# Scatters of sorted rows one or two tiles at a time, and the result sums of four tiles in three pieces

### What is the reference?

```python
def reference(x, Wq, Wk, Wv, Wo, router_DE, gating_EDF, up_EDF, down_EFD):   # x is 2 x 2048 x 128
    # attention: 16 query heads on 4 key heads of size 8, keys within 128 tokens on either side
    x = _layernorm(x + attention(x, Wq, Wk, Wv, Wo))
    # mixture of 8 experts, two of them for each token
    probs = softmax(x @ router_DE)
    weights, indices = top_k(probs, 2)
    norm_weights = softmax(weights)
    full_weights = sum(one_hot(indices) * norm_weights)
    down = (silu(x @ gating_EDF) * (x @ up_EDF)) @ down_EFD        # of every expert, F = 256
    return _layernorm(x + sum_over_experts(down * full_weights))
```

### Which lines change?

The order of the same instructions changes on four engines; none is added or taken away.

- POOL, batch 0 of the sort: two tiles a step in steps 17 to 20 become one tile a step in steps 18 to 25. Batch 1: two tiles a step, steps 26 to 29 in place of 25 to 28. Batch 2: two tiles in units 1, 3, 4 and 5 become one tile a unit in units 2 to 9. Batch 3 stays in units 12 to 15, two tiles each.
- DVE, groups of the first half: the 22 operations at the end of unit 26 + 3g become operations 0 to 2 in that unit, 3 to 9 in the next and 10 to 21 in the one after.
- ACT's `normalised` of group g moves from unit 28 + 3g to 30 + 3g, SP's store from unit 31 + 3g to 34 + 3g. The reads stay at 28 + 3g. The store of group 0 now stands ahead of the read of group 2 instead of group 1; those of groups 2 and 3 come after the last unit.

```diff
@@ SP
-                    if k == UNITS + RES_IN + 3 * g + XIN + 2:
+                    if k == UNITS + RES_IN + 3 * g + XIN + 5:
                         results_out(0, g)
@@ POOL, step(s)
-                for m in range(NT // RT_TILES - 1):
-                    j = s - (8 * m + 17)
-                    if 0 <= j < 4:
-                        sort_batch(m, 2 * j, 2 * j + 2)
+                if 18 <= s < 26:
+                    sort_batch(0, s - 18, s - 17)
+                if 26 <= s < 30:
+                    sort_batch(1, 2 * (s - 26), 2 * (s - 26) + 2)
@@ POOL, units
-                j = k - 12
-                if 0 <= j < 4:
-                    sort_batch(NT // RT_TILES - 1, 2 * j, 2 * j + 2)
+                if 2 <= k < 10:
+                    sort_batch(2, k - 2, k - 1)
+                if 12 <= k < 16:
+                    sort_batch(3, 2 * (k - 12), 2 * (k - 12) + 2)
                 if k >= 2:
                     rows_back(k - 2)
@@ ACT, units
-                    if k == UNITS + RES_IN + 3 * g + 5:
+                    if k == UNITS + RES_IN + 3 * g + 7:
                         normalised(0, g)
@@ DVE
-            def combined(b, g):
-                for n in range(CB_OPS):
+            def combined(b, g, first=0, last=CB_OPS):
+                for n in range(first, last):
                     combine_op(4 * b + g, n)
@@ DVE, units
-                    if k == UNITS + RES_IN + 3 * g + 3:
-                        combined(0, g)
+                    for j, (first, last) in enumerate(((0, 3), (3, 10), (10, CB_OPS))):
+                        if k == UNITS + RES_IN + 3 * g + 3 + j:
+                            combined(0, g, first, last)
```

More of the change, by code:

```diff
@@ L515, in _ @@
                         results_in(0, g)
-                    if k == UNITS + RES_IN + 3 * g + XIN + 2:
+                    if k == UNITS + RES_IN + 3 * g + XIN + 5:
                         results_out(0, g)
             for g in range(4):
-                if UNITS + RES_IN + 3 * g + XIN + 2 >= NU:
+                if UNITS + RES_IN + 3 * g + XIN + 5 >= NU:
                     results_out(0, g)
@@ L1114, in _ @@
             for g in range(4):
-                if UNITS + RES_IN + 3 * g + 5 >= NU:
+                if UNITS + RES_IN + 3 * g + 7 >= NU:
                     normalised(0, g)
@@ L1434, in _ @@
                 for g in range(4):
-                    if k == UNITS + RES_IN + 3 * g + 3:
-                        combined(0, g)
+                    for j, (first, last) in enumerate(((0, 3), (3, 10), (10, CB_OPS))):
+                        if k == UNITS + RES_IN + 3 * g + 3 + j:
+                            combined(0, g, first, last)
             hidden_out(NU - 1)
             for g in range(4):
-                if UNITS + RES_IN + 3 * g + 3 >= NU:
-                    combined(0, g)
+                for j, (first, last) in enumerate(((0, 3), (3, 10), (10, CB_OPS))):
+                    if UNITS + RES_IN + 3 * g + 3 + j >= NU:
+                        combined(0, g, first, last)
             for g in range(4):
```

### What does the profiler show before the change?

The page is one execution under the profiler, slowest core; times in us unless marked ns, Lnnn a source line. Parts: engine busy times, 40 slices in busy tenths (PEclk is TensorE's granted clock), DMA queues, the critical chain, the costliest instruction groups (busy, mean ns, idle before and its releaser), DMA issues.

```text
span 727.2 us, 12182 instructions
## 1 busy us (share of the span) xinstructions
PE 527.9 (73%) x3784; PEld 321.3 (44%) x3784; DVE 376.1 (52%) x856; ACT 282.6 (39%) x499; POOL 281.4 (39%) x380
## 2 busy tenths in 40 slices
PE   3699989999878979988638886637673786567700
PEld 2354544545435435445323434526453675455600
DVE  0546665757564745665634734205632246554346
ACT  2036565646542534553314662114321242333312
POOL 2211465353520655520570132854456354333310
PEclk8559898979885887885666998857887798777855
DMA  7342322523324125103020010112112222332141
GB/s 160 44 88 41 72 71 56 117 32 54 108 45 89 39 52 118 19 14 59 1 71 20 17 32 15 53 49 56 44 55 70 62 58 82 88 85 73 38 129 44
DMA packets 77598, 44.00 MB, mean 61 GB/s; under 512 B 40259, under 2 KB 73032, under 8 KB 76769
## 3 DMA queue, kind: packets, MB, share of 16 engines
q1 hardware_dynamic: 70320, 33.81, 21.6%
q0 software_dynamic: 4608, 8.47, 3.7%
q10 hardware_dynamic: 2608, 0.95, 0.7%
HBM read 26.06 MB, written 17.92 MB: 60 GB/s over the span
## 4 chain that ended last, share of the span: by engine, by line
PE 46%; DVE 17%; issue 13%; DMA 6%; another core or an unknown queue 4%; POOL 4%; ACT 4%; SPq 4%; ACTq 0%; POOLq 0%; DVEq 0%
PE pV L760 10%; PE pX L685 4%; PE pX L724 4%; PE pX L949 3%; DVE mp L1278 3%; PE pX L929 2%; PE pX L697 2%; DMA probs<-ys 2%; PE pM L810 2%; PE pX L715 2%; DVE rden L1327 2%; PE pX L931 2%; PE pM L779 2%; PE pX L930 2%
## 5 line engine op out<-in xcount | busy, mean ns | idle before, releaser
L1278 DVE TENSOR_REDUCE mp<-pX 128x4 f32<-128x1024 f32 (+4 forms) x128 | 149.8, 1184 | 96.4 <-PE pX L689 58.3
L1023 ACT ACTIVATE probs<-pX 128x1024 f32<-128x1024 f32 x152 | 153.7, 1024 | 102.7 <-PE pX L715 77.5
L633 POOL DMA_INDIRECT ys<-vx,dest x80 | 77.9, 974 | 117.7 <-ACT vx L1088 95.9
L760 PE MATMUL pV<-probs,vx 128*32 128x512 f32 (+1 forms) x736 | 100.2, 645 | 0.4 <-ACT probs L1021 0.4
L724 PE MATMUL pX<-q,kx 50*128 50x512 f32 x248 | 70.5, 562 | 15.7 <-DVE mp L1278 10.1
L685 PE MATMUL pX<-kx,q 48*128 48x512 f32 (+4 forms) x256 | 69.7, 541 | 14.8 <-DMA q<-q_scr 10.7
L617 POOL DMA_INDIRECT xs<-xr,slot x64 | 63.2, 987 | 18.8 <-issue 18.3
L1386 DVE TENSOR_TENSOR probs<-probs,pX 128x512 f32<-128x512 f32 x40 | 27.5, 686 | 64.0 <-ACT probs L1080 56.2
L949 PE MATMUL pX<-we,probs 128*128 x320 | 49.3, 304 | 14.9 <-issue 7.9
L929 PE MATMUL pX<-we,qh 128*128 x80 | 42.2, 528 | 18.6 <-issue 12.7
L949 PEld LDWEIGHTS pX<-we,probs 128*128 128x128 f32 x320 | 46.1, 221 | 15.9 <-issue 15.9
(11 more groups left out here) (154 smaller groups left out, 848.3 us busy)
## 6 DMA issues: line engine op xcount, KB each, us to landing
q<-q_scr SPq DMA_DIRECT2D x46, 128.0 KB
xt<-xs SPq DMA_DIRECT2D x80, 65.0 KB
xt<-xT SPq DMA_DIRECT2D x8, 512.0 KB, 5.7
probs<-ys SPq DMA_DIRECT2D x16, 256.0 KB
q_scr<-qh SPq DMA_DIRECT2D x32, 64.0 KB
q<-stage SPq DMA_DIRECT2D x128, 2.0 KB
xr<-x SPq DMA_DIRECT2D x8, 256.0 KB, 6.2
raw<-wgu SPq DMA_DIRECT2D x4, 512.0 KB, 6.1
```

The lines of the kernel that those rows point to most:

```text
L633: pool.indirect_dma_start(ys[:, :], bass.IndirectOffsetOnAxis(ap=dest[:, k, h:h + 1], axis=0), ysb[:, k % YOUT, h, :], None, bounds_check= ...
L760: mm = pe.matmul(pV[row:row + 32, cols], vx[:, chunk, pr, :], src[:, pr, cols], start=n == 0, stop=True, skip_group_check=True)
L1023: act.activation(dst, src[:], ACT.Exp).then_inc(exp_done, 1)
L1278: dve.tensor_reduce(mp[:, t % 2, 0, :, i, :], src[:, :, 0:2 * n].rearrange("p r (c v k) -> p r v c k", v=NV, k=32), AX.XY, ALU.max).then_i ...
```

### How long did it take before?

| | |
|---|---|
| median of 3 runs | 730.8 us (722.57 to 731.28) |
| profiled execution | 729.33 us, of which 727.2 us is the span of its instructions |
| mean granted TensorE clock | 0.779 of full |
| busy, share of the span | PE 73%, DVE 52%, ACT 39%, POOL 39% |
| indirect DMAs | 64 scatters (L617), 80 writes back (L633) |

### Did it help?

Change in run time: -7.4%.

The changed kernel takes 676.1 us (median of 10 runs, 672.8 to 685.6); the kernel before took 730.8 in the same comparison (10 runs, 722.6 to 732.4). The ratio is 0.926, with an interval of 0.923 to 0.930. The forecast of 693 is 17 us too high; 676.1 lies one microsecond above the lower end of its range, 675 to 716. The profiled execution took 676.58 us, with a span of 674.4 and a mean granted clock of 0.843.

The account below looks back on a forecast made before the run. No engine is full; the prediction blamed stands beside long scatter runs and the result groups in units 26 to 37. Sum: 729.3 - 5.3 - 2.6 - 9.4 - 20.6 + 1.6 = 693.0 us, range 675 to 716.

Parts of the forecast that it names:

- a run of four or less does not: Beside POOL's scatters: only runs longer than about four slow ACT and DVE until drained; shorter ones cost nothing.
- its sign of being wrong: Scatters: the prediction is wrong if stands of 5 us or more show beside runs of four, or none beside the 14.
- Batch 0: First run of eight scatters becomes twos, PE's stand of 5.26 us goes: minus 5.3 us, between 0 and 5.3.
- Batch 1: Run of 16 scatters becomes 14, its stretch ends two scatters earlier; the last four cost nothing: minus 2.6 us.
- Batch 2: Units 2 to 9 take 6.2 us each, 49.6 in place of 59.0: minus 9.4; bounds minus 17.3 and plus 8.5.
- The brake keeps most runs at four: Units 2 to 9: POOL's writes wait for `y_done` of their unit, so POOL stops when ACT is late.
- DVE's sums: Units 26 to 37: groups cost 30.0 us, 2.8 and ACT's norm 6.6 stay: minus 20.6; minus 27.2 if the norm hides.
- The end: ACT's norm of the fourth group moves to unit 39, ahead of the last two weighings: plus 1.6 us, nothing at best.
- Gaps not the scatters': Rival: something else causes the stands beside scatters; only DVE's part and the end count: 710.3 us, chance 0.05.
- pieces not hidden: Rival: DVE stands in each unit of the groups and PE waits, so nothing is won there: 713.6 us, chance 0.12.
- slower: Rival: units 2 to 9 each take 13.9 us, a slow stretch eight units long: 754.6 us, chance 0.05.
- POOL saturated: Rival: POOL stays saturated in units 2 to 9, batch 2 costs 8.5 us more than before: 710.9 us, chance 0.14.

Follow-up runs that it names:

- scatters alone: Kernel before with only POOL's part of the change (scatters of batches 0 to 2 spread), DVE, ACT and SP as before: 706.3 us, ratio 0.973.

### Why was the prediction right or wrong?

- **What bounds the kernel.** Right that the stretches beside scatters are the scatters' (scatters alone win 2.7%) and that DVE's part in units 26 to 37 is the larger one. The step that failed is the rule read from the earlier trace rows, that "a run of four or less does not" slow ACT and DVE. ACT stands for 3 us beside fours, under the 5 us that the prediction named as its sign of being wrong, but not nothing. It had been read off one place whose longest wait was PE's; there, too, beside the four at 274.42, the trace before has PE's signal for sums that end at 277.27 rise only at 280.65. What the runs show in its place: PE's signals come late beside a run, the later the longer it is, and ACT and DVE wait for them; ACT stands from 3 to 6 us into a run, in runs of four to six until about a microsecond after the run, whether rows are moved or not. Two requests are over before that (248.80 to 251.30, no stand). So "its input ready", said of ACT in the earlier trace rows, rests on modelled ends: ACT's 476.10 in the earlier trace rows follows PE's signal at 476.08, DVE's 386.03 in the earlier trace rows one at 386.00.
- **Batch 0.** The stand is worth 5.4, as priced (5.3). The term is 9.5 (11.1 between the two profiled executions), since PE's work then runs at a granted clock of 0.98 in place of 0.84; that part was not in the sum.
- **Batch 1.** Tile 25 is 2.9 us shorter (27.7 to 24.8), predicted 2.6; the mean of eight executions is 26.0 (23.9 to 28.2). It is not kept: tiles 26 to 31 grow by 4.0 (51.4 to 55.5; mean of eight 54.0), in part beside the last four scatters (405.3 to 410.2 us), which the prediction costed at nothing. The term is 0.
- **Batch 2.** -6.7 for -9.4. "The brake keeps most runs at four" failed. POOL comes late from the norm of step 33, and each weighing is done by the time it gets to its writes, so that the first run is 14 long and units 2 and 3 take 9.3 and 9.0 us; the next units come in pairs, one long and one short (8.9 and 4.3), beside runs of eight.
- **DVE's sums.** Mis-sized: of the 9.4 us that were to stay, 1.5 stay (48.2 - 12 x 3.89). The third piece and ACT's norm are both hidden. The bound of 27.2 is passed, too, since the clock is 1.00 where the nine units ahead have 0.92. The sum priced stands alone; 12.6 of the 28.5 us are PE's own work at the higher clock.
- **The end.** +1.6 was not there: ACT's norm of the fourth group is hidden.
- **The rivals.** Gaps not the scatters', pieces not hidden, slower: fallen. POOL saturated has part of the mechanism (a run of 14, then two of eight) without its price.

The errors partly cancel: batch 0, DVE and the end come out 14 us better, batches 1 and 2 some 6 worse. That makes 8 of the 17 us by which the forecast missed; the other 9 lie in stretches that the change does not touch. That 676 still lies in the range, by one microsecond, is in part luck.

### What carries over to other kernels?

Price indirect DMAs by their number, not by bytes: here each further one of 128 rows beside a chain that waits for TensorE's signals cost 1.0 to 1.5 us, in a row or one at a time. Spreading them won time in batch 0, where two and two stood apart, and in part in batch 2; postponing them won none, since POOL joined them to a run again. Where an engine stands with its input ready by a matmul's modelled end, read when the matmul's semaphore rose. A long block of small operations on one engine in this pipelined loop cost more than its stand, since TensorE then worked at a lower clock (0.80, and 1.00 with three pieces); three pieces in three turns cost 1.5 us in twelve units.

### What did the runs show of the hardware?

Twelve indirect DMAs without a row to move cost as much as with 128 rows each (696.5 and 696.5 us). Beside runs of them PE's signals rise late, by 12.5 us beside runs of twelve (the median of the latest), and DVE's and ACT's don't; a register move of SyncE took 0.70 us in the run of sixteen (at 579.46) and 0.03 at its start (573.12). The same 12 units of the same matmuls ran at a granted clock of 0.76 with PE waiting for DVE and at 1.00 without, so that PE's line of gate products was busy for 13.2 us and 10.7.
